# Expert up weights in one transfer, and the products with the queries of a linear attention on VectorE

### What is the reference?

```python
def step(S, xs):
    r_t, k_t, v_t, w_t = xs
    o_t = jnp.einsum('bhk,bhkv->bhv', r_t, S) + jnp.sum(r_t * bonus * k_t, -1, keepdims=True) * v_t
    S = S * w_t[..., None] + k_t[..., None] * v_t[..., None, :]
    return (S, o_t)
```

```python
for e in range(E):
    m = (flat_idx == e)[:, None]
    xe = jnp.where(m, x_rep, 0.0)
    h = jax.nn.silu(xe @ w1[e].T) * (xe @ w3[e].T)
    out = h @ w2[e].T
    y = y + jnp.where(m, out, 0.0)
y = jnp.sum(y.reshape(T, K, -1) * expert_weights[..., None], axis=1)
```

### What does the change do?

In L2Ffn the expert weights lie in DRAM expert by expert, `w1`, `w3` and `w2` side by side. A tile's `w1` and `w3` come in one transfer of 384 KB, `w2` in a second of 192 KB behind it; the expert's number is read once for a tile and kept in a register, where it was read for each transfer. The up transfer of group q+2 is issued when `w3` of group q is done; before, `w1`'s was issued when `w1` of group q was done.

In L1Attn the products with the queries go to VectorE, each issued behind the next pair's product with the keys and ahead of the next pair's scan. The copy of the decay goes to ScalarE. GpSimd has no work left in L1Attn.

The order strings of all engines and the places of the extra products are laid out anew; of these the diff shows the first line (SyncE's and GpSimd's whole).

```diff
--- before.py
+++ after.py
@@ -2169,11 +2169,11 @@
                                         "g", "bonus"]
                              + [a for p in n for a in [f"vb{p}"] + ([f"os{(p - 3) // 2}"] if p in (3, 5, 7) else [])] + ["os3"]
                              + [*GroupNorm.PE, "y"])
-        self.act = self.steps("l1a_act", [*Norm.ACT, "w1", "x1", "x1e", "r", "ww1", "ks", "ew", "wd", "vs", "silu", *GroupNorm.ACT])
+        self.act = self.steps("l1a_act", [*Norm.ACT, "w1", "x1", "x1e", "r", "ww1", "ks", "ew", "wd", "decay", "vs", "silu", *GroupNorm.ACT])
         self.dve = self.steps("l1a_dve", [*Norm.DVE, "delta", "delta0", "lerp"] + [f"{a}{j}" for j in range(5) for a in ("m", "in")]
-                              + ["zeros", "rbk", "clear", "bv"] + [f"{a}{p}" for p in n for a in ("kv", "scan")]
+                              + ["zeros", "rbk", "clear", "bv"]
+                              + [a for p in n for a in [f"kv{p}"] + ([f"rt{p - 1}"] if p else []) + [f"scan{p}"]] + ["rt7"]
                               + ["o", "gn", "gnw", "gated", "x"])
-        self.gps = self.steps("l1a_gps", ["decay"] + [f"rt{p}" for p in n])
         self.norm = Norm(core, self)
         self.gn = GroupNorm(core, self, "t6", lambda eng: eng.wait_ge(self.dve.sem, self.dve.at("o")), "centre_v", "mean_v")
 
@@ -2262,10 +2262,10 @@
             self.pe_spread(eng, p)
             yield
             if p in (3, 5, 7):
-                eng.wait_ge(u.gps.sem, u.gps.at(f"rt{p - 2}"))
+                eng.wait_ge(u.dve.sem, u.dve.at(f"rt{p - 2}"))
                 self.pe_key_sums(eng, (p - 3) // 2)
                 yield
-        eng.wait_ge(u.gps.sem, u.gps.at("rt7"))
+        eng.wait_ge(u.dve.sem, u.dve.at("rt7"))
         self.pe_key_sums(eng, 3)
         yield
         yield from self.gn.pe(eng)
@@ -2309,6 +2309,9 @@
         eng.wait_ge(u.dve.sem, u.dve.at("zeros"))
         eng.activation(late, early, ACT.Exp, scale=-1.0).then_inc(u.act.sem, u.act.one("wd"))
         yield
+        eng.wait_ge(u.act.sem, u.act.at("wd"))
+        eng.copy(k.b("t13", s), k.b("t12", s)).then_inc(u.act.sem, u.act.one("decay"))
+        yield
         eng.wait_ge(u.pe.sem, u.pe.at("v"))
         eng.wait_ge(u.act.sem, u.act.at("wd"))
         eng.copy(k.b("t8", s), k.psum[s][2][:]).then_inc(u.act.sem, u.act.one("vs"))
@@ -2369,21 +2372,21 @@
         eng.wait_ge(u.act.sem, u.act.at("vs"))
         eng.tensor_tensor(k.b("t2", s), k.b("t8", s), k.psum[s][0][:], ALU.mult).then_inc(u.dve.sem, u.dve.one("bv"))
         yield
-        step = lambda ap: ap.rearrange("p (o b t) -> p o b t", o=2, t=T)
         for p in range(self.STEPS // 2):
-            w = k.wide(s, self.WORK[p % 4], 2)
-            eng.wait_ge(u.pe.sem, u.pe.at(f"vb{p}"))
-            if p >= 4:
-                eng.wait_ge(u.pe.sem, u.pe.at(f"os{p // 2 - 2}"))
-            eng.tensor_tensor(step(w)[:, :, :, 1:T], early("t9").unsqueeze(1).broadcast_to([128, 2, NB, T - 1]),
-                              step(k.banks[s][:, 0:2 * G])[:, :, :, 0:T - 1], ALU.mult).then_inc(u.dve.sem, u.dve.one(f"kv{p}"))
-            yield
+            self.dve_keys(eng, p)
+            yield
+            if p:
+                self.dve_queries(eng, p - 1)
+                yield
             eng.wait_ge(u.dve.sem, u.dve.at(f"kv{p}"))
             if p == 0:
-                eng.wait_ge(u.gps.sem, u.gps.at("decay"))
+                eng.wait_ge(u.act.sem, u.act.at("decay"))
+            w = k.wide(s, self.WORK[p % 4], 2)
             eng.tensor_tensor_scan(w, k.wide(s, 12, 2), w, 0.0, ALU.mult, ALU.add)\
                .then_inc(u.dve.sem, u.dve.one(f"scan{p}"))
             yield
+        self.dve_queries(eng, 7)
+        yield
         eng.wait_ge(u.pe.sem, u.pe.at("os3"))
         eng.tensor_tensor(k.b("t6", s), k.b("t2", s), k.psum[s][2][:], ALU.add).then_inc(u.dve.sem, u.dve.one("o"))
         yield
@@ -2400,18 +2403,22 @@
         eng.tensor_tensor(k.b("x", s), k.b("x", s), k.psum[s][0][:], ALU.add).then_inc(u.dve.sem, u.dve.one("x"))
         yield
 
-    def pool_program(self, eng):
-        k, u, s = self.k, self, self.s
-        eng.wait_ge(u.act.sem, u.act.at("wd"))
-        eng.wait_ge(u.dve.sem, u.dve.at("zeros"))
-        eng.tensor_copy(k.b("t13", s), k.b("t12", s)).then_inc(u.gps.sem, u.gps.one("decay"))
-        yield
-        for p in range(self.STEPS // 2):
-            w = k.wide(s, self.WORK[p % 4], 2).rearrange("p (o n) -> p o n", o=2)
-            eng.wait_ge(u.dve.sem, u.dve.at(f"scan{p}"))
-            eng.tensor_tensor(w, w, k.b("t3", s).unsqueeze(1).broadcast_to([128, 2, G]), ALU.mult)\
-               .then_inc(u.gps.sem, u.gps.one(f"rt{p}"))
-            yield
+    def dve_keys(self, eng, p):
+        k, u, s = self.k, self, self.s
+        step = lambda ap: ap.rearrange("p (o b t) -> p o b t", o=2, t=T)
+        early = per_batch(k.b("t9", s))[:, :, 0:T - 1].unsqueeze(1).broadcast_to([128, 2, NB, T - 1])
+        eng.wait_ge(u.pe.sem, u.pe.at(f"vb{p}"))
+        if p >= 4:
+            eng.wait_ge(u.pe.sem, u.pe.at(f"os{p // 2 - 2}"))
+        eng.tensor_tensor(step(k.wide(s, self.WORK[p % 4], 2))[:, :, :, 1:T], early,
+                          step(k.banks[s][:, 0:2 * G])[:, :, :, 0:T - 1], ALU.mult).then_inc(u.dve.sem, u.dve.one(f"kv{p}"))
+
+    def dve_queries(self, eng, p):
+        k, u, s = self.k, self, self.s
+        w = k.wide(s, self.WORK[p % 4], 2).rearrange("p (o n) -> p o n", o=2)
+        eng.wait_ge(u.dve.sem, u.dve.at(f"scan{p}"))
+        eng.tensor_tensor(w, w, k.b("t3", s).unsqueeze(1).broadcast_to([128, 2, G]), ALU.mult)\
+           .then_inc(u.dve.sem, u.dve.one(f"rt{p}"))
 
 
 def add_expert(k, u, gate, eng, e, product, bank):
@@ -2439,7 +2446,8 @@
 
     SPARE = "3333222333-----2---2---2---2---2---2---2--2"
 
-    N, GROUPS, EACH, HID, PARTS = 15, 8, 2, 384, ("w1", "w3", "w2")
+    N, GROUPS, EACH, HID = 15, 8, 2, 384
+    PARTS = {"up": (0, 768), "w2": (768, 384)}
 
     def __init__(self, core, prev, s, turn):
         super().__init__(core, prev, s, turn)
@@ -2488,9 +2496,15 @@
     def results(self, q, n=1):
         return self.sorted()[:, q * 256:min((q + n) * 256, self.N * 128)]
 
-    def part(self, name, q, j, c=0, n=1):
-        at = (self.EACH * (q % 2) + j) * self.HID + c * 128
-        return self.k.expert[self.s][name][:, at:at + n * 128]
+    def part(self, name, q, j):
+
+        width = self.PARTS[name][1]
+        at = (self.EACH * (q % 2) + j) * width
+        return self.k.expert[self.s][name][:, at:at + width]
+
+    def up(self, name, q, j, c):
+        at = (self.HID if name == "w3" else 0) + c * 128
+        return self.part("up", q, j)[:, at:at + 128]
 
     def part_in(self, name, q):
 
@@ -2502,7 +2516,7 @@
         for c in chunks:
             for j in range(self.tiles(q)):
                 at = (2 * G if name == "w3" else 0) + (c * self.EACH + j) * 128
-                mm = eng.matmul(k.banks[s][:, at:at + 128], self.part(name, q, j, c), self.turned(self.EACH * q + j),
+                mm = eng.matmul(k.banks[s][:, at:at + 128], self.up(name, q, j, c), self.turned(self.EACH * q + j),
                                 start=True, stop=True)
         if chunks[-1] == 2:
             mm.then_inc(u.pe.sem, u.pe.one(f"{name}{q}"))
@@ -2512,7 +2526,7 @@
         eng.wait_ge(u.act.sem, u.act.at(f"silu{q - 1}" if q else "xt0"))
         if q == 0:
             eng.wait_ge(u.dve.sem, u.dve.at("xt1"))
-        eng.wait_ge(*self.part_in("w1", q))
+        eng.wait_ge(*self.part_in("up", q))
         self.pe_product(eng, "w1", q, (0, 1, 2))
 
     def pe_gate(self, eng, q):
@@ -2521,7 +2535,6 @@
             eng.wait_ge(u.dve.sem, u.dve.at(f"hid{q - 1}"))
         else:
             eng.wait_ge(u.act.sem, u.act.at("xt2"))
-        eng.wait_ge(*self.part_in("w3", q))
         self.pe_product(eng, "w3", q, (0, 1))
         yield
         eng.wait_ge(u.dve.sem, u.dve.at(f"y{q - 1}" if q else "xt3"))
@@ -2535,7 +2548,7 @@
             for c in range(3):
                 at = (c * self.EACH + j) * 128
                 mm = eng.matmul(k.psum[s][3][:, 256 + j * 128:384 + j * 128], self.hidden(q)[:, at:at + 128],
-                                self.part("w2", q, j, c), start=c == 0, stop=c == 2)
+                                self.part("w2", q, j)[:, c * 128:(c + 1) * 128], start=c == 0, stop=c == 2)
         mm.then_inc(u.pe.sem, u.pe.one(f"w2{q}"))
 
     def pe_program(self, eng):
@@ -2690,7 +2703,7 @@
         eng.tensor_reduce(k.b("t14", s, first)[:, 120:135], past, AX.X, ALU.add).then_inc(u.dve.sem, u.dve.one("expert"))
         yield
         eng.wait_ge(u.dve.sem, u.dve.at("expert"))
-        eng.tensor_scalar(k.at_expert[s][first, :], k.b("t14", s, first)[:, 120:135], 7.0, float(self.HID), ALU.min, ALU.mult)\
+        eng.tensor_scalar(k.at_expert[s][first, :], k.b("t14", s, first)[:, 120:135], 7.0, 3.0 * self.HID, ALU.min, ALU.mult)\
            .then_inc(u.dve.sem, u.dve.one("at_expert"))
         yield
 
@@ -2774,14 +2787,25 @@
```

(120 more changed lines are left out.)

### What did one profiled run look like?

The page is one execution under the profiler, slowest core; times in us unless marked ns, Lnnn a source line. Parts: engine busy times, 40 slices in busy tenths (PEclk is TensorE's granted clock), DMA queues, the critical chain, the costliest instruction groups (busy, mean ns, idle before and its releaser), DMA issues.

```text
span 2791.6 us, 56740 instructions
## 1 busy us (share of the span) xinstructions
PE 2424.4 (87%) x23478; PEld 1589.4 (57%) x23478; DVE 1557.4 (56%) x3302; ACT 1221.3 (44%) x2086; POOL 440.6 (16%) x319
## 2 busy tenths in 40 slices
PE   4999898688999889869999979977899997997788
PEld 2574455575557445666556535566655743566755
DVE  3436867346543966625654495652664368663255
ACT  3445255464435334455434524545434451544432
POOL 0002411220000530122000051121200024112120
PEclk9999899899999999989999999999999998997978
DMA  6000000652000000264000000046300000005500
GB/s 239 2 1 1 1 10 8 181 164 78 14 2 1 1 5 6 68 190 161 19 6 1 1 1 9 5 118 198 107 14 5 1 1 1 2 2 164 172 8 9
DMA packets 79297, 137.85 MB, mean 49 GB/s; under 512 B 18112, under 2 KB 65344, under 8 KB 78144
## 3 DMA queue, kind: packets, MB, share of 16 engines
q1 hardware_dynamic: 74512, 121.56, 14.0%
q0 software_dynamic: 4384, 10.36, 1.2%
q10 hardware_dynamic: 144, 2.29, 0.2%
HBM read 118.05 MB, written 16.12 MB: 48 GB/s over the span
## 4 chain that ended last, share of the span: by engine, by line
PE 54%; DVE 19%; issue 7%; SPq 7%; ACT 5%; DMA 3%; POOL 2%; DVEq 0%; ACTq 0%
SPq L2783 3%; PE psum L232 3%; SPq L2784 3%; DVE tmp L2384 3%; PE psum L238 3%; PE psum L2505 3%; PE psum L534 2%; PE psum L556 2%; PE psum L517 2%; PE psum L904 2%; PE psum L915 2%; DVE tmp L2378 2%; PE psum L507 2%; PE psum L567 2%; PE psum L496 2%
## 5 line engine op out<-in xcount | busy, mean ns | idle before, releaser
L2505 PE MATMUL psum<-tmp,moe_weights 128*128 128x128 f32 x1440 | 192.0, 290 | 82.6 <-DMA moe_weights<-expert_d 78.6
L3223 PEld LDWEIGHTS psum<-consts 128*128 128x128 f32 x1492 | 203.0, 202 | 91.3 <-issue 89.5
L3223 PE MATMUL psum<-consts 128*128 128x128 f32 x1492 | 234.1, 297 | 0.0
L2505 PEld LDWEIGHTS psum<-tmp,moe_weights 128*128 128x128 f32 x1440 | 180.3, 203 | 93.6 <-issue 78.4
L2412 POOL TENSOR_TENSOR tmp<-tmp 128x1024 f32<-128x1024 f32 x64 | 164.0, 2565 | 165.5 <-DVE tmp L2384 165.5
L2384 DVE TENSOR_TENSOR_SCAN tmp<-tmp 128x1024 f32<-128x1024 f32 x64 | 177.2, 2772 | 0.9
L261 ACT ACTIVATE tmp<-psum 128x512 f32<-128x512 f32 x104 | 61.9, 595 | 209.1 <-PE psum L232 209.1
L203 ACT ACT_TABLE_LOAD x105 | 134.7, 1283 | 20.2 <-PEq L3276 18.4
L1555 ACT COPY tmp<-psum 128x512 f32<-128x512 f32 x128 | 74.8, 584 | 143.1 <-PE psum L1481 143.1
L2615 DVE TENSOR_TENSOR tmp<-tmp,psum 128x768 f32<-128x768 f32 x64 | 57.7, 903 | 121.6 <-PE psum L2505 121.6
L238 PE MATMUL psum<-tmp,consts 128*128 128x512 f32 x208 | 114.1, 636 | 11.6 <-ACT tmp L261 11.0
(11 more groups left out here) (410 smaller groups left out, 5274.1 us busy)
## 6 DMA issues: line engine op xcount, KB each, us to landing
moe_weights<-expert_d SPq DMA_DIRECT2D x360, 192.0 KB, 2.7
moe_weights<-moe_d SPq DMA_DIRECT2D x4, 4120.0 KB, 13.1
results<-tmp SPq DMA_DIRECT2D x24, 256.0 KB, 3.3
tmp<-sorted SPq DMA_DIRECT2D x8, 512.0 KB, 4.3
tmp<-sorted SPq DMA_DIRECT2D x8, 448.0 KB, 5.4
weights<-weights_d SPq DMA_DIRECT2D x1, 2243.0 KB, 25.1
weights<-weights_d ACTq DMA_DIRECT2D x1, 2232.0 KB, 15.7
consts<-consts_d SPq DMA_DIRECT2D x1, 2102.5 KB, 15.6
```

Source lines behind the costliest of these rows:

```text
L2505: mm = eng.matmul(k.banks[s][:, at:at + 128], self.part(name, q, j, c), self.turned(self.EACH * q + j), start=True, stop=True)
L3223: eng.matmul(bank[:, 0:columns], k.const("centre"), k.c[:, 0:columns], start=True, stop=True)
```

### How fast was the old version?

| | |
|---|---|
| device time, median of 3 | 2789.22 us (2768.36 to 2803.52) |
| the profiled execution's own time | 2793.42 us |
| its span | 2791.6 us |
| mean granted TensorE clock | 0.938 |
| PE, PEld busy | 2424.4 us (87%), 1589.4 us (57%) |
| DVE, ACT busy | 1557.4 us (56%), 1221.3 us (44%) |
| POOL busy | 440.6 us (16%) |
| window 930 to 1030 us, in L1Attn of both streams | DVE busy 84.43, PE 80.66, POOL 49.69 us |
| window 490 to 650 us, in L2Ffn of both streams | PE busy 121.97, ACT 79.58, DVE 63.18 us |

### Did it help?

New time over old: 0.9845, so faster.

The changed kernel takes 2745.64 us (median of 4, 2722.52 to 2752.52) against 2792.15 us before, a ratio of 0.9845 with a 95% interval of 0.9801 to 0.9890: 1.55% or 43 us faster. The forecast was 2744 us.

What follows compares the result with a forecast made beforehand. The prediction took L2Ffn to be bound in part by SyncE's one-by-one issuing of expert transfers and L1Attn by VectorE. Its sum was 2789 - 60 + 15 = 2744 us, range 2690 to 2790.

Steps and rivals of the forecast that it cites:

- L2Ffn is bound in part by SyncE's issuing, 60 us off: In L2Ffn: SyncE issues 240 transfers for 360 and reads 120 numbers for 360, which takes 60 us off.
- the later start of the up transfer has a group's time as slack and should cost nothing: In L2Ffn: issuing the up transfer later has a group's time to spare, so it costs 0 us.
- L1Attn pays about 15 us net: In L1Attn: 64 products add 76 us to VectorE; faster scans, other instructions, a shorter last product and waits leave 15 us.
- a shorter last product on the path: In L1Attn: the last product of each of eight passes shrinks from 2.36 to 1.19 us, 9 us in all.
- the new layout counts zero, 25 us to either side: Whole kernel: the new layout of the pieces brings 0 us, with an uncertainty of 25 us either way.

### Why was the prediction right, and where its steps were not?

**The main cause.** The kernel got faster because SyncE reads each tile's expert number once and no longer three times. SyncE takes its transfers in a fixed order, and in L2Ffn TensorE waited for them: the kernel before needed 1.04 us for a transfer with its reading (12 in 12.43 us), about half of it the reading. The kernel before with nothing changed but one reading for a tile took 2714.4 us, ratio 0.9731 (0.9690 to 0.9772), 75 us less. Part of that came with TensorE's granted clock, 0.940 to 0.952 against 0.930 to 0.946; where both kernels had the same clock, their executions lay 46 to 63 us apart. SyncE's share of the chain that ended last fell from 7% to 3%, TensorE's waits for up weights from 78.6 to 40.1 us, and the stretch from L2Attn's end to L2Ffn's end from 739.5 to 665.9 us in four turns. In the other direction, the changed kernel with three transfers and three readings for a tile, its layout kept, took 2822.5 us; with three transfers and one reading it took 2744.7 us, the changed kernel's time of 2745.6 us.

**The step "L2Ffn is bound in part by SyncE's issuing, 60 us off".** The place was right and the size near: SyncE's share of the chain fell from 7% to 1%, and with both parts of the change in the old layout the stretch was 52.9 us shorter. But its ground was wrong. The forecast took the 60 us from the number of transfers, 240 for 360, and called the readings an addition. With `w1` and `w3` apart again, 360 transfers and one reading for each tile, the changed kernel took as long as without: no gain from the transfers saved can be seen, within some 15 us. The 1.06 us of a transfer had been taken as one cost, where the trace of the kernel before had its parts on lines of their own:

```profile
L2783 SPq TENSOR_LOAD <-at_expert x360: 262/269/651, 489.1 to 2640.8; - x180
L2783 SPq FUSED_REGOPS  x360: 147/147/182, 489.6 to 2641.1; - x180
...
L2784 SPq DMA_DIRECT2D moe_weights<-expert_d x360: 327/333/1276, 490.1 to 2641.5; - x180
```

Durations are in ns, min/median/max: 0.27 us for the load and 0.15 us for register operations belong to the reading, 0.33 us to the issue. A repeated reading of the same table entry should have been priced by itself.

**The step "the later start of the up transfer has a group's time as slack and should cost nothing".** Wrong. `w1`'s transfer used to be issued when the `w1` products of the group two before it were done, and is now issued with `w3`'s, behind the `w3` products. Doing only this in the kernel with one reading moved the ratio from 0.9731 to 0.9842 (2714.4 to 2733.5 us) and TensorE's waits for up weights from 40.1 to 64.4 us; the waits grew in every turn. The price is some 20 to 30 us; the two ratios' intervals just touch, so it is not well known. The likely reason is that two streams share SyncE. Its fixed order mixes both streams' transfers, so one that waits for a free buffer holds back the other stream's behind it, and bursts of 8 transfers last over 9 us in the changed kernel where the first, without such waits, lasts 5.83. This link is read from the timeline and was not tried by itself. Nor was the changed kernel run with the up transfers issued early. The loss hid in the sum: 75 us gained by fewer readings, less 20 to 30 given back, leaves 45 to 55 where the forecast had 60.

**The step "L1Attn pays about 15 us net".** Right in size, and in the parts that can be seen. The kernel before with the queries on VectorE alone, in the old layout, took 2801.6 us, ratio 1.0053 (1.0024 to 1.0081), 15 us more (7 to 23). The 64 products last 1.21 us each (1.19 forecast), 78 us; the scans gave back 31 us, 2772 to 2282 ns on average (33 forecast); other instructions of VectorE gave back 19 us (15 forecast). VectorE's busy time, where overlapping instructions count once, rose by 19 us (1557.4 to 1576.5). The forecast's 9 us for a shorter last product on the path were not tried by themselves. In the new layout the same comparison, 2744.0 us with the queries on GpSimd and 2745.6 us without, is too blunt to show 15 us or deny it.

Why the scans gave time back: beside GpSimd the scan, both of whose inputs are in SBUF, lasted 2259 to 3987 ns, without it 2260 to 2291; the product with the keys, one of whose inputs is in PSUM, lasted 1171 to 1205 ns beside GpSimd and 1172 to 1206 without. That agrees with the Trainium skill, "SBUF — State Buffer", section "SBUF: two separate sides", by which a VectorE instruction with two SBUF inputs and a GpSimd instruction that reads SBUF need the same pair of ports, which one of them holds for its whole length.

**The step "the new layout counts zero, 25 us to either side".** Right within what can be measured. Both parts in the old layout had a ratio of 0.9866 (0.9824 to 0.9908), in the new one 0.9845 (0.9801 to 0.9890). The new layout moved time from one stretch to the other.

The stretch from L0Ffn's end in the first stream to L1Xattn's end in the second, which holds L1Attn, grew by 32.1 us over four turns in the changed kernel's profile, and a part of that is the clock of that one execution. Here is the second turn's stretch in two kernels with the same program there, first the changed one, then the one with `w1` and `w3` apart and one reading (window, its length, busy us of PE, PEld, DVE, ACT, POOL, granted clock, DMA share, GB/s):

```profile
871.38:1064.59 193.21, 173.49 (x1203) 94.42 (x1203) 132.83 (x165) 80.31 (x135) 15.12 (x8) 0.89 0.01 2
```

```profile
875.90:1054.48 178.58, 159.92 (x1203) 86.50 (x1203) 132.58 (x165) 80.00 (x135) 15.12 (x8) 0.96 0.01 3
```

VectorE was busy 133 us in both. TensorE took 14 us more for the same 1203 products at a granted clock of 0.89 than at 0.96, and the stretch was 15 us longer. A single stretch of a single profile is thus no measure of differences of that size.

That the sum, 2744 us, came within 2 us of the measured 2745.6 is luck in part: two errors met, as the forecast underrated the readings and left out the price of the late issue. The parts measured one by one, 75 less 20 to 30 less 15 us, make 30 to 40 us, against 43 for the whole; that they do not meet exactly lies within their intervals.

### What carries over to other kernels?

Price an issuing engine's queue by its lines. Here the value read into a register again and again, for transfers that share an address, cost about as much as issuing the transfers, and the cure was to keep the register, not to join the transfers. When transfers are joined, look at what the joined one must wait for; here the piece that could have come earliest was tied to the latest. The best kernel of this study, at 2714 us, has neither the joined transfers nor the move to VectorE. Moving work from GpSimd to a nearly full VectorE costs its duration less what GpSimd's interference gives back, here 78 less 31 us of scans and 19 us of other instructions.

### What did the runs show of the hardware that was not expected?

A reading of an SBUF table entry into a SyncE register occupied that engine for 0.53 us: a turn's first burst of 12 transfers took 12.43 us with 12 readings and 8.20 us with 4. The first and third turns give 0.58 and 0.59 us, and in the new layout the second turn gives 0.41 us (12.54 and 9.24 us). The instruction that issues the transfer took 0.33 us. The load instruction itself had a median of 0.27 us. By the Trainium skill, "DMA: Bandwidth & Descriptors", section "Latency and other measured facts", such a load has a floor of about 600 ns; the trace's minimum of 0.262 us is below it, and the measurement decides.

Transfers of 384 KB landed in 4.1 us (median) and those of 192 KB in 2.9 us in the changed kernel. The larger one is the cheaper by the byte, and the kernel's time did not show it: 2745.6 us with it, 2744.7 us with transfers of 192 KB alone.
